# Finishing three chunks of a cosine-attention stage on GpSimd instead of VectorE

## The diff under test

For chunks 0, 1 and 2 GpSimd adds the constant row and, once VectorE has inverted the sums, scales and adds to the rows, in three whole-chunk operations. They stand in GpSimd's program between the stores and the mask loads of the fourth and the seventh S step of the next chunk (places 3 and 6), and for chunk 2 at its end. VectorE keeps the inversion, now after step 8. Chunk 3 is finished by VectorE as before. Semaphores are added where the work passes from one engine to the other.

```diff
+            def add_tot(c):
+                pool.wait_ge(sums_kept, (c + 1) * len(BANKS))
+                pool.wait_ge(tot_kept, 1)
+                nc.gpsimd.tensor_tensor(fin[:, :, :], fin[:, :, :], tot[:, :].unsqueeze(1).broadcast_to([P, R, A]),
+                                        ALU.add).then_inc(tot_added, 1)
+            def finish(c):
+                w = slice(c * R, (c + 1) * R)
+                pool.wait_ge(sums_inverted, c + 1)
+                nc.gpsimd.tensor_tensor(fin[:, :, 0:D], fin[:, :, 0:D], rden[:, :].unsqueeze(2).broadcast_to([P, R, D]),
+                                        ALU.mult).then_inc(sums_scaled, 1)
+                pool.wait_ge(sums_scaled, c + 1)
+                nc.gpsimd.tensor_tensor(res[:, w, :], res[:, w, :], fin[:, :, 0:D], ALU.add).then_inc(out_ready, 1)
             for st in S_STEPS:
                 store_u(st)
+                place = sum(a.c == st.c for a in S_STEPS[:st.o])
+                if st.c >= 1 and place == 3:
+                    add_tot(st.c - 1)
+                if st.c >= 1 and place == 6:
+                    finish(st.c - 1)
                 if st.o == R - 2:
                     pool.wait_ge(masks_widened, 16 * (len(S_STEPS) - R) // 4)
                 if R <= st.o + 2 < len(S_STEPS):
                     load_mask(S_STEPS[st.o + 2])
+            add_tot(C - 2)
+            finish(C - 2)
...
-            def add_tot(c, rows):
-                dve.wait_ge(sums_kept, (c + 1) * len(BANKS))
-                w = slice(rows[0], rows[-1] + 1)
-                pro.link(nc.vector.tensor_tensor(fin[:, w, :], fin[:, w, :],
-                                                 tot[:, :].unsqueeze(1).broadcast_to([P, len(rows), A]), ALU.add))
-            def invert_sums():
+            def invert_sums(c):
+                dve.wait_ge(tot_added, c + 1)
                 pro.link(nc.vector.reciprocal(rden[:, :], fin[:, :, D]))
-                pro.link(nc.vector.tensor_scalar(rden[:, :], rden[:, :], col(C_SIG), None, ALU.mult))
+                nc.vector.tensor_scalar(rden[:, :], rden[:, :], col(C_SIG), None, ALU.mult).then_inc(sums_inverted, 1)
...
                 if st.c >= 1:
-                    if k == 3:
-                        add_tot(st.c - 1, low)
-                    if k == 5:
-                        add_tot(st.c - 1, high)
-                    if k == 7:
-                        invert_sums()
-                    if k in (9, 11, 13, 15):
-                        finish(st.c - 1, range(k - 9, k - 7))
+                    if k == 8:
+                        invert_sums(st.c - 1)
```

More of the change, by code:

```diff
@@ L366, in gat_then_cosine_diffusion @@
         tot_psum = sem("tot_psum")
+        tot_kept = sem("tot_kept")
         ne_ready = sem("ne_ready")
@@ L383, in gat_then_cosine_diffusion @@
         sums_kept = sem("sums_kept")
+        tot_added = sem("tot_added")
+        sums_inverted = sem("sums_inverted")
+        sums_scaled = sem("sums_scaled")
         out_ready = sem("out_ready")
@@ L1501, in _ @@
                     nc.vector.tensor_scalar(tot[:, 0:D], ps[:, 7, 0:D], col(C_E0), EDGE * H_SCALE, ALU.mult, ALU.mult)
-                    nc.vector.tensor_scalar(tot[:, D:A], col(C_E0), EDGE * H_SCALE * N, None, ALU.mult)
+                    nc.vector.tensor_scalar(tot[:, D:A], col(C_E0), EDGE * H_SCALE * N, None,
+                                            ALU.mult).then_inc(tot_kept, 1)
                     for hf in range(2):
```

## What the kernel has to compute

```python
# second layer; h is relu(layernorm(x)), adj is a 0/1 matrix of 4096 x 4096
norms = jnp.maximum(jnp.linalg.norm(h, axis=-1), COS_EPS)
sim   = h @ h.T / (norms[:, None] * norms[None, :])
attn  = jax.nn.softmax(beta * sim * adj, axis=1)
diffusion = adj_norm @ h - h
return x + diffusion + jax.nn.sigmoid(alpha) * (attn @ h - h)
```

## Where the time went without the edit

| what | us |
|---|---|
| median of 3 runs (lowest to highest) | 640.85 (640.83 to 642.03) |
| the profiled execution's own time | 640.51 |
| its span | 638.6 |
| TensorE, VectorE, ScalarE, GpSimd busy | 611.6, 525.0, 330.8, 250.0 |
| window 450 to 470 us: TensorE, VectorE, GpSimd busy | 20.00, 19.89, 9.40 |
| TensorE waiting for VectorE's L1432, 440 to 510 us | 1.7 |
| TensorE waiting for VectorE's L1441, 608 us to the end | 0.4 |

### One profiled run, no edit

How to read it: one execution, slowest core, us unless ns; L and a number is a source line. 1 busy time by engine, 2 the same in 40 slices (tenths; PEclk the granted TensorE clock), 3 DMA queues, 4 the chain that set the end, 5 groups by cost and what they waited for, 6 DMA issues and landing times.

```text
span 638.6 us, 18567 instructions
## 1 busy us (share of the span) xinstructions
PE 611.6 (96%) x8009; PEld 531.9 (83%) x8009; DVE 525.0 (82%) x717; ACT 330.8 (52%) x550; POOL 250.0 (39%) x266
## 2 busy tenths in 40 slices
PE   6999999999999999999997799998999999999996
PEld 6789899999999988888883576776777778888995
DVE  6889999999999967451534697997999789998997
ACT  3470223143242551210204778889887887878780
POOL 4889979678597151000002202554441032000000
PEclk9999999999999999999998799999999999999999
DMA  6983999999996004799988596998997299999993
GB/s 155 104 78 23 105 107 107 106 91 92 104 92 60 0 2 63 124 154 199 135 131 179 161 206 162 295 296 267 285 308 218 57 224 305 225 214 175 204 204 107
DMA packets 151095, 97.83 MB, mean 153 GB/s; under 512 B 111344, under 2 KB 136048, under 8 KB 151024
## 3 DMA queue, kind: packets, MB, share of 16 engines
q0 software_dynamic: 33840, 65.02, 58.4%
q1 hardware_dynamic: 117184, 31.80, 28.1%
HBM read 105.19 MB, written 37.75 MB: 224 GB/s over the span
## 4 chain that ended last, share of the span: by engine, by line
PE 70%; DMA 14%; DVE 6%; issue 5%; ACT 3%; POOL 2%; DVEq 0%; SPq 0%; ACTq 0%; POOLq 0%
PE ps L994 13%; DMA masks<-adjT 12%; PE ps L908 9%; PE ps L905 9%; PE ps L910 9%; PE ps L1007 8%; PE ps L1009 7%; PE ps L1010 7%; PE ps L966 4%; DMA scratch<-adj 2%; DVE stage L1414 1%; PE ps L864 1%; DVE stage L1441 1%; POOL rstd L478 1%; ACT adj L784 1%
## 5 line engine op out<-in xcount | busy, mean ns | idle before, releaser
L1007 PE MATMUL ps<-cbuf,stage 128*128 128x129 f16 x1008 | 179.2, 221 | 10.1 <-DVE stage L1432 9.3
L1009 PE MATMUL ps<-cbuf,stage 128*128 128x128 f16 x1008 | 179.3, 223 | 0.0
L1010 PE MATMUL ps<-cbuf,stage 128*128 128x129 f16 x1008 | 179.0, 220 | 0.0
L905 PE MATMUL ps<-gbuf,wt 128*128 (+1 forms) x688 | 121.1, 219 | 0.8 <-DVE wt L1224 0.8
L908 PE MATMUL ps<-gbuf,wt 128*128 (+1 forms) x688 | 121.2, 223 | 0.0
L910 PE MATMUL ps<-gbuf,wt 128*128 (+1 forms) x688 | 121.0, 218 | 0.0
L994 PE MATMUL ps<-gbuf 128*128 128x512 f16 x480 | 118.6, 384 | 1.9 <-ACT wt L768 1.9
L1007 PEld LDWEIGHTS ps<-cbuf,stage 128*128 128x128 f16 x1008 | 97.9, 97 | 23.8 <-DVE stage L1432 11.9
L1224 DVE SCALAR_TENSOR_TENSOR wt<-ps,disd,adj 128x1024 f32<-128x1024 f32 x86 | 109.1, 1280 | 5.3 <-ACT ps L653 0.7
L966 PE MATMUL ps<-stage,adj 128*128 128x256 f16 x1024 | 112.1, 273 | 0.1
L966 PEld LDWEIGHTS ps<-stage,adj 128*128 128x128 fp8e5 x1024 | 100.0, 98 | 12.0 <-DVE res L1319 0.3
(11 more groups left out here) (169 smaller groups left out, 1126.0 us busy)
## 6 DMA issues: line engine op xcount, KB each, us to landing
scratch<-adj POOLq DMA_DIRECT2D x48, 512.0 KB, 5.2
adj<-adjT POOLq DMA_DIRECT2D x64, 256.0 KB, 9.9
masks<-adjT POOLq DMA_DIRECT2D x10, 1024.0 KB, 9.2
adj<-masks POOLq DMA_DIRECT2D x40, 256.0 KB, 4.9
res<-x SPq DMA_DIRECT2D x4, 512.0 KB, 6.5
adj<-adjT POOLq DMA_DIRECT2D x1, 2048.0 KB, 20.5
out<-res SPq DMA_DIRECT2D x3, 512.0 KB, 4.8
adj<-scratch SPq DMA_TRANSPOSE x48, 5.7
```

The source lines that it names most:

```text
L905: pe.matmul(acc(fb, r, A), high[:, w], G[:, 0:A], start=t == 0 and isinstance(k0, int) and r % BK == 0, stop=False, skip_group_check=True)
L1007: pe.matmul(acc(4, r, A), hi, hp[:, st.t, 0:A], start=first and r % BK == 0, stop=False, skip_group_check=True)
L1009: pe.matmul(acc(4, r, D), hi, hp[:, st.t, A:A + D], start=False, stop=False, skip_group_check=True)
L1010: mm = pe.matmul(acc(4, r, A), lo, hp[:, st.t, 0:A], start=False, stop=False, skip_group_check=True)
```

## Forecast, written ahead of the run

The prediction took TensorE to bound the stage. It summed 640.85 + 5.5 (late mask) + 1 (lower clock) - 0.8 (VectorE relieved) = 646.5 us, with 641.5 to 650 as the range.

## Timing with the edit

Run time went up by 2.1%.

| | us |
|---|---|
| before, median of 4 runs (lowest to highest) | 641.44 (640.83 to 642.32) |
| changed, median of 4 runs (lowest to highest) | 656.62 (649.55 to 663.53) |
| ratio, 95% interval | 1.0212 [1.0167, 1.0257] |
| profiled executions: own time, span, before | 640.51, 638.6 |
| profiled executions: own time, span, changed | 657.59, 655.7 |

The changed kernel is slower, by about 15 us in the medians. In later comparisons some runs of the kernel before, too, took up to 655.1 us, at a lower granted clock, where its others took 638.4 to 646.6; the medians here take in all runs, and the ratios leave such runs of either kernel out.

A forecast was written before the change was run, and what follows sets the result against it.

The forecast's parts named there:

- A late mask: Chunk 1: GpSimd blocks for the inversion, step 10's mask lands near 469.3, VectorE stalls 6.5 us, TensorE loses 5 to 6.
- In chunk 2 no mask load follows, and in chunk 3 GpSimd is free, so neither loses: Chunks 2 and 3: no mask load follows place 6 in chunk 2, GpSimd is free in chunk 3; no loss.
- 0 to 1 us: Time gained by taking about 4 us of finishing work per chunk off VectorE, mostly at the tail; 0.8 in the sum.
- 1 us: TensorE, idling for 5 us in chunk 1, may be granted the lower clock for a while; counted as 1 us.

## Looking back

### Why the kernel got slower, and where the prediction failed

The prediction was slower, 646.5 us with 641.5 to 650; measured were 656.62. The way was right, the size was not, because the larger of two causes was missing from it.

**The main cause, which the prediction did not have: GpSimd's operations hold VectorE's up.** Adding the constant row, scaling and adding to the rows read SBUF on GpSimd, and VectorE's masking operations (`u_low`, `mask_u` and `mask_x`) read two SBUF tensors each. While one of GpSimd's ran (1.9 to 3.1 us), one VectorE operation beside it took 2.9 to 3.5 us instead of 1.22 to 1.28. Per chunk VectorE was rid of 4.1 us of work (8 scalings of 0.345, two additions of 0.69) and lost about 5.8 (three operations, each some 1.7 to 2.2 us longer), in lumps that TensorE couldn't bridge: in chunk 1 its matmuls waited 8.1 us for VectorE instead of 2.1. With GpSimd's operations replaced by fills that only write (the chunks' results are then left unfinished), no VectorE operation was stretched. Two kernels in which GpSimd never stood still for VectorE, one with its operations and one with the fills, give the price: 83.6 - 78.1 = 5.5 us in chunk 1, 69.4 - 65.8 = 3.6 in chunk 2 and 61.0 - 58.1 = 2.9 at the end, 12.0 of the 15.3 us that the profiled execution of the changed kernel lost in the three. These are two single executions, that with the fills the fastest of its ten. By the ratios of their runs to the kernel before, 1.0151 and 1.0050, whose intervals overlap, the operations cost 1.0%, about 6.5 us, and 0.5% stays unexplained; all ten runs with the fills (637.09 to 647.10) lie below the four with the operations (652.20 to 652.82). The end is the firmest number: it took 61.0 us in each of the four kernels in which GpSimd finished chunk 2 with these operations, whatever they did before, and 58.0 to 58.1 in three of the other four; the exception, the fills behind a pause of 3.0 us, took 62.6 us, with 2.9 us of waits for transposed blocks that no held operation explains. The Trainium skill states the rule (SBUF — State Buffer, section Who interferes with whom): a VectorE instruction with two SBUF inputs contends with a GpSimd instruction that reads SBUF, not with one that only writes it. The traces agree on both halves, and on a third: VectorE's operation of the first graph layers (`L1251`, L1224 before), with one input in PSUM and one in SBUF, never took longer than 1.30 us, though GpSimd added integers (1.3 us each) beside it.

**"A late mask": right in kind, too small a share, and mis-sized.** The prediction said that GpSimd would block after the seventh store until VectorE had inverted the sums, issue the load of step 10's mask near 464.4 us (its own terms add up to 464.1), have it at 469.3 and stall VectorE for 6.5 us. GpSimd did block, for 3.9 us; the load went out at 468.6, since the two operations took 2.9 and 3.0 us and not 1.9 and 2.4; it landed near 471.7. But VectorE, held up itself, stood idle for it only 2.0 us. With all finishing left on VectorE and GpSimd only made to stand still, 8.6 us ahead of that load, VectorE waited 3.6 us for the mask, and it cost 5.1 us in chunk 1 of the profiled execution and 0.6% [0.2%, 1.0%] of the time. So the 5.5 us that the prediction gave to a late mask are near what one costs by itself; in the changed kernel VectorE, held up, was ready for the mask only at 469.7 us, so most of the delay was hidden.

**What the prediction left out of that term: everything else in GpSimd's queue.** Behind the blocked instruction stand the stores and the following loads too. They then leave in a burst. In the profiled execution of the changed kernel this ended mildly; moving the two mask loads of a chunk that stood behind GpSimd's data operations ahead of them, step 10's among them, made it worse, 664.26 us, with 17.5 us of waits for the next masks. With fills and the mask loads ahead, 659.90 us, a mask load took up to 22.5 us to land. Moving GpSimd's scaling and addition three places on in chunk 1, so that it never stood still, brought 652.39 us. By the profiled executions the standing still costs 87.0 - 83.6 = 3.4 us in the changed kernel, and 98.2 - 83.6 = 14.6 us with the mask loads ahead. That the earlier place costs this is shown; whether by the pause itself or by where it puts the transfers is not. In both kernels with the mask loads ahead and the pause a transpose was issued inside the burst, and it took 23.7 and 27.1 us; where it was issued at the burst's end it took 10.5 us (the changed kernel) and 12.4 (the pause of 8.6 us without GpSimd's operations), and little was lost. But transposes of 27.3 and 21.2 us came without any burst as well, so a meeting of the two is likely and not shown. The wide scatter of the changed kernel, 649.55 to 663.53 us, proves nothing either, since the kernel before ran from 638.4 to 655.1 us in later comparisons.

**"In chunk 2 no mask load follows, and in chunk 3 GpSimd is free, so neither loses": failed.** They lost 3.3 and 3.0 us. This is the failed step. It asked only what waits for GpSimd's queue, and priced GpSimd's and VectorE's operations as if each ran alone.

**"0 to 1 us" from relieving VectorE: at its lower end.** With GpSimd never standing still and only filling, and VectorE rid of all finishing work between the chunks but the inversion, the three parts took 78.1, 65.8 and 58.1 us against 78.0, 66.1 and 58.0, a gain of 0.1 us in all and none at the tail, where the prediction saw most of it; the sum had put in 0.8. VectorE's work there hid behind TensorE, full at 9.37 us for four steps.

**"1 us" for the clock: too low.** Behind TensorE's idle time around 470 us the granted clock fell to the 1.2 GHz level, 3.4 us of clock in all, of which 2.9 fell on TensorE's work; without the standing still, 0.74 and 0.83 in two windows, 1.7 us.

### What to carry to other kernels

Before moving elementwise work from VectorE to GpSimd, list what VectorE does meanwhile: if its operations read two SBUF tensors and GpSimd's read SBUF, the two take turns, and a busy VectorE gets the moved work back as waiting (here 4.1 us of work taken off it returned as 5.8 us per chunk). Let an engine that issues DMAs wait for no other engine between them: it dams up all transfers behind it, and the burst can cost far more than the pause (a pause of 3.1 us cost 14.6 us in one kernel here, one of 8.6 us cost 5.1 in another). And first ask whether the relieved engine sets the pace; here it did not, so there was nothing to win.

### What the runs showed of the hardware that was not expected

- GpSimd's scaling of 128x1024 f32 took 1.9 us at 548.9 us, where it was VectorE's operation, begun 0.15 us earlier, that was held (3.15 us), and 2.8 to 2.9 where VectorE's, begun 0.17 to 0.18 us earlier, ended first after its usual 1.2 to 1.3 us. A VectorE operation of 1.2 us took up to 3.45.
- GpSimd fills of 128x1024 f32 (0.96 us each) ran beside VectorE's two-input operations without a trace on either.
- Of six transfers issued by GpSimd in 5 us, with a transpose of the SyncE queue among them, one took 22.5 us to land instead of about 5, and the transpose 23.7 instead of 4 to 10.
- Single mask loads were late in some executions also where nothing had been changed: VectorE waited 11.9 us for one in chunk 2 of a kernel that differs only in chunk 3, and two transposes took 27.3 and 21.2 us there.
